# K projections one slot later, and a rounded context in two buffers written earlier by GpSimd

### What does this kernel compute?

```python
q = jnp.einsum('bpm,hmd->bphd', fp8_round(query_input), fp8_round(W_Q)) + b_Q
k = jnp.einsum('bpm,hmd->bphd', fp8_round(key_input), fp8_round(W_K)) + b_K
v = jnp.einsum('bpm,hmd->bphd', fp8_round(value_input), fp8_round(W_V)) + b_V
scores = jnp.einsum('bqhd,bkhd->bhqk', q, k) / attn_scale
scores = jnp.where(causal[None, None], scores, jnp.float32(IGNORE))
pattern = jax.nn.softmax(scores, axis=-1)
z = jnp.einsum('bkhd,bhqk->bqhd', v, pattern)
out = jnp.einsum('bqhd,hdm->bqm', z, W_O) + b_O
```

### What does the change do?

The K projections of pairs 2 to 7 move from step 3 of a pair to step 4, in which they stand behind the scores of units 10 and 11 and the transposes of unit 4. ScalarE and VectorE read them a step later as well. The rounded context gets a second buffer, so that even and odd sequences alternate; GpSimd writes it in steps 46 to 49, a quarter each, in place of two quarters each in steps 52 and 53, and no longer waits for this round's last V projection.

```diff
 TABLE_OWN = ([(2 * TT * p + 1, "V", p + 1) for p in range(PAIRS - 1)]
-             + [(2 * TT * p + n, job, p + 2) for p in range(PAIRS - 2) for n, job in ((3, "K"), (6, "Q"))])
+             + [(2 * TT * p + n, job, p + 2) for p in range(PAIRS - 2) for n, job in ((4, "K"), (6, "Q"))])
...
-        cq_s, x1qT_s = view(0, DC, SEQ, dt=BF16), view(0, DC, SEQ, dt=BF16)
+        cq_even, x1qT_s = view(0, DC, SEQ, dt=BF16), view(0, DC, SEQ, dt=BF16)
         EARLY = used[0]
         x1q_s = view(0, TT, DIM, dt=FP8)
+        cq_odd = view(0, DC, SEQ, dt=BF16)
...
+        def rounded_context(batch):
+
+            return cq_odd if batch % 2 else cq_even
...
-                    last = mm(B6, wK[:, k, p * P:(p + 1) * P], cq_s[:, k, :], start=k == 0, stop=k == DC - 1)
+                    last = mm(B6, wK[:, k, p * P:(p + 1) * P], rounded_context(r.i + (p < 2))[:, k, :], start=k == 0, stop=k == DC - 1)
...
-                        last = mm(B7[:, t * P:(t + 1) * P], cq_s[:, k, t * P:(t + 1) * P], wV[:, k, p * P:(p + 1) * P],
+                        last = mm(B7[:, t * P:(t + 1) * P], rounded_context(r.i + (p < 1))[:, k, t * P:(t + 1) * P], wV[:, k, p * P:(p + 1) * P],
...
                 if n == 0:
                     po.wait_ge(g_ca, at(r.i, 1, 2))
                     if r.own:
-                        po.wait_ge(p7, r.number("V", PAIRS - 1) + 1)
-                signal(G.tensor_tensor(quarter(cq_s, n), quarter(cT_s, n), quarter(qm_s, n), ALU.subtract), n, g_cq)
+                        po.wait_ge(p7, r.number("vTk") + 1)
+                signal(G.tensor_tensor(quarter(rounded_context(r.i + 1), n), quarter(cT_s, n), quarter(qm_s, n), ALU.subtract), n, g_cq)
...
-                    if r.ahead and u in (52, 53):
-                        context_subtract(r, 2 * u - 104)
-                        context_subtract(r, 2 * u - 103)
+                    if r.ahead and u in range(46, 50):
+                        context_subtract(r, u - 46)
```

### What does the profiler show before the change?

The page is one execution under the profiler, slowest core; times in us unless marked ns, Lnnn a source line. Parts: engine busy times, 40 slices in busy tenths (PEclk is TensorE's granted clock), DMA queues, the critical chain, the costliest instruction groups (busy, mean ns, idle before and its releaser), DMA issues.

```text
span 1502.6 us, 27935 instructions
## 1 busy us (share of the span) xinstructions
PE 1295.6 (86%) x8082; PEld 858.6 (57%) x8159; DVE 1049.4 (70%) x3195; ACT 671.8 (45%) x1771; POOL 678.0 (45%) x933
## 2 busy tenths in 40 slices
PE   4489899899899899899899898842999999999980
PEld 2266576576576576576576565442566665666650
DVE  5778767767767767767767767687566666666656
ACT  1166656656656656656656656522112112121210
POOL 2135425425425424524534524305466666666654
PEclk9689999999999999999999999965999999999995
DMA  4300000000000001001001000463132222322327
GB/s 158 99 2 15 29 29 15 29 29 15 29 30 15 29 9 35 29 2 43 29 1 43 2 1 30 163 230 120 36 49 45 46 48 43 49 43 48 47 41 227
DMA packets 58268, 74.46 MB, mean 50 GB/s; under 512 B 9104, under 2 KB 45456, under 8 KB 57776
## 3 DMA queue, kind: packets, MB, share of 16 engines
q1 hardware_dynamic: 42096, 54.21, 10.7%
q0 software_dynamic: 16064, 18.93, 7.8%
HBM read 51.06 MB, written 22.05 MB: 49 GB/s over the span
## 4 chain that ended last, share of the span: by engine, by line
PE 65%; DVE 17%; ACT 8%; issue 7%; DMA 2%; POOL 1%; SPq 0%; DVEq 0%; POOLq 0%; ACTq 0%
PE PS L700 16%; PE PS L633 10%; PE PS L723 7%; PE PS L617 7%; PE PS L544 6%; ACT arena L790 5%; PE PS L607 4%; DVE arena L987 3%; PE PS L534 2%; ACT w3L L766 2%; PE PS L479 2%; PE PS L714 2%; PE PS L505 2%; PE PS L471 2%; DVE w3H L996 1%
## 5 line engine op out<-in xcount | busy, mean ns | idle before, releaser
L1371 POOL TENSOR_SCALAR arena<-arena 128x512 f32<-128x512 f32 (+3 forms) x512 | 277.3, 546 | 414.4 <-DVE arena L992 411.1
L790 ACT ACTIVATE arena<-arena 128x512 f32<-128x512 f32 (+3 forms) x512 | 285.4, 558 | 158.4 <-DVE arena L987 154.3
L700 PE MATMUL PS<-arena 128*128 x572 | 271.3, 597 | 0.7 <-DVE arena L1240 0.7
L987 DVE CUSTOM_DVE_ANT_0 arena<-PS,cst 128x512 f32<-128x512 f32 (+3 forms) x512 | 243.6, 476 | 9.9 <-PE PS L607 9.8
L617 PE MATMUL PS<-cst,arena 128*128 128x128 f32 x1280 | 224.7, 288 | 19.1 <-ACT arena L809 10.5
L607 PE MATMUL PS<-w3L 64*128 64x512 f32 (+3 forms) x1536 | 190.2, 353 | 12.5 <-DVE arena L987 12.1
L617 PEld LDWEIGHTS PS<-cst,arena 128*128 128x128 f32 x1280 | 142.2, 143 | 101.1 <-issue 47.1
L871 ACT ACTIVATE hTH<-PS 128x512 fp32r<-128x512 f32 x71 | 42.4, 597 | 323.8 <-PE PS L714 323.8
L1410 POOL DMA_INDIRECT sum_rows<-arena,scatter_l x71 | 114.7, 1616 | 116.3 <-DVE arena L1264 110.1
L633 PE MATMUL PS<-arena 128*64 128x512 f32 (+3 forms) x1024 | 154.8, 443 | 8.9 <-DVE w3L L902 8.1
L809 ACT ACTIVATE arena<-PS 128x512 f32<-128x512 f32 (+3 forms) x256 | 110.2, 430 | 112.6 <-PE PS L617 112.6
(11 more groups left out here) (158 smaller groups left out, 2146.9 us busy)
## 6 DMA issues: line engine op xcount, KB each, us to landing
arena<-in_xT SPq DMA_DIRECT2D x8, 512.0 KB, 3.7
arena<-in_cT SPq DMA_DIRECT2D x8, 512.0 KB, 4.7
arena<-in_x SPq DMA_DIRECT2D x8, 512.0 KB, 3.9
x_rows<-arena SPq DMA_DIRECT2D x8, 512.0 KB, 3.0
sum_rows<-arena SPq DMA_DIRECT2D x8, 512.0 KB, 4.1
arena<-in_W3T SPq DMA_DIRECT2D x1, 4096.0 KB, 15.4
arena<-in_W1T SPq DMA_DIRECT2D x4, 1024.0 KB, 18.7
arena<-in_b SPq DMA_DIRECT2D x2, 2048.0 KB, 10.8
```

The costliest lines, as they stand in the source:

```text
L700: last = mm(PS[:, bank + h, :], xgT[:, h, k * P:(k + 1) * P], w_e[:, k * FF:(k + 1) * FF], start=k == 0, stop=k == DC - 1)
L790: A(prob[:, b, 0:n], prob[:, b, 0:n], ACT.Exp, bias=smin[:, b:b + 1], scale=-1.0, accum_out=ssum[:, b:b + 1]).then_inc(a_e, 1)
L987: V.tensor_tensor_reduce(prob[:, b, 0:n], PS[:, score_bank(r, u), 0:n], cst[:, C_MASK + SEQ - n:C_MASK + SEQ], 1.0, 3.0 * FAR, ALU.add, AL ...
L1371: G.tensor_scalar(prob[:, b, 0:n], prob[:, b, 0:n], sinv[:, b:b + 1], 1.0, ALU.mult, ALU.mult).then_inc(g_n, 1)
```

### How long did it take before?

| | |
|---|---|
| time, median of 3 | 1507.03 us (1506.61 to 1507.78) |
| profiled execution | 1504.39 us, its span 1502.6 us |
| granted TensorE clock, mean | 0.949 |
| TensorE matmul, busy | 1295.6 us (86%) |
| VectorE, busy | 1049.4 us (70%) |
| ScalarE, busy | 671.8 us (45%) |
| GpSimd, busy | 678.0 us (45%) |
| one middle round, 447.9 to 564.0 us | 116.10 us: TensorE 108.26, VectorE 84.79, ScalarE 71.68, GpSimd 48.58 |

### What was expected?

TensorE was taken to bound the attention rounds, busy 108.26 of 116.10 us in one. Gains and losses by pair summed to +0.55 us a round, about +4 us over seven or eight rounds, to 1511 us; predicted 1510.5, range 1497 to 1518.

### What happened to the run time?

Slower: a run takes 1.8% more time than it did.

The changed kernel took 1535.12 us (median of 6 runs, 1531.32 to 1537.44), beside 1507.76 us for the kernel before in the same sessions. The ratio is 1.0176, with a 95% interval of 1.016 to 1.0193: about 27 us slower. The span of its profiled execution is 1535.6 us; before it was 1502.6 us, so the traces differ by 33.0 us. The profiled execution of the changed kernel was the longest of its six (1537.44 us).

What follows compares the result with a forecast made beforehand.

Steps and rivals of the forecast that it cites:

- The removed waits come back elsewhere: TensorE at the K projections: most of the 13.9 us for bank 6 and 6.1 us for GpSimd was expected back elsewhere.
- The way to the other side: Q finds bank 6 free in time as VectorE runs earlier; 20 us go, giving 1487 us; chance of faster 0.28.
- Pair 4 loses 0.8 us a round, pair 5 some 0.2 by the K move: Pair 4 has no wait to absorb K's read and Q about 0.85 us later; pair 5's ScalarE and VectorE chain is already late.
- Pair 0 gains 0.35 us, as an output product stands behind K; pairs 1 to 3 stay, as long products stand between K and Q: Per round: pair 0 gains 0.35 us; pairs 1 to 3 keep their time, with 1 to 2 us products between K and Q.
- The context part gains 0.1 us a round: At K of pair 0, 0.1 of 0.9 us counted as gain, since busy ScalarE holds up Q just behind it.

### Why was the prediction wrong?

The prediction was 1510.5 us (1497 to 1518); the kernel took 1535.12 us. **The main cause is the new place of the K projections**: with that alone the kernel took 1524.66 us against 1506.74. That is some 18 us, of the 27 that the whole change cost. In the new step both K and, above all, its readout stand behind other work, and the Q projection, which needs the same PSUM bank, waits 29.8 us over the run for VectorE's rest of K, in place of 2.8. The rest comes from GpSimd's new steps for the rounded context: with the context part alone, K back in its old step, the kernel took 1519.6 us, 13 more than before. By themselves the two parts cost 31 us, together 27, so they do not simply add. A round was forecast to lose 0.55 us and lost 4.30 in the trace.

- *The removed waits come back elsewhere.* Right. The 13.9 us in front of K fell to 2.4 and the 6.1 us for GpSimd to nothing. The waits of the scores for the row minimum rose from 12.1 to 30.9 us, since K had only filled that time. The way to the other side, that Q finds its bank free in time and the kernel takes 1487 us, did not come: with the K move alone Q waited 29.8 us.
- *Pair 4 loses 0.8 us a round, pair 5 some 0.2 by the K move.* Right for pair 4, which lost 0.76 us with the K move alone; pair 5 lost 0.07, a third of the forecast. In pair 4 ScalarE reads K behind the exponential of the next unit, and Q waits 0.88 us there. In pair 5 the wait is longer (1.09 us) but falls in a chain that was late anyway.
- *Pair 0 gains 0.35 us, as an output product stands behind K; pairs 1 to 3 stay, as long products stand between K and Q.* Wrong, and this is the first step that failed. The K move alone cost pair 0 0.85 us, pair 1 0.50 and pair 3 0.39; only pair 2 stayed. A long product between K and Q does keep TensorE busy, but VectorE reads that product out first. K's rest stands in its list behind the readout of the output product of K's own step. Before, that was the product of step 3, and the one of step 4 still ran ahead of Q; now it is the one of step 4, the last long product ahead of Q. K's rest became late by the very product that I took for its cover. The kernel before in pair 0 (L915 is the readout of an output product, L902 K's rest, L527 Q):

```profile
536.33 0.42 DVE L915 TENSOR_TENSOR arena<-PS,arena 128x256 f32<-128x256 f32 x1 [1.98 <-PE PS L544]
...
536.95 0.75 DVE L902 SCALAR_TENSOR_TENSOR w3L<-PS,arena,w3L 128x512 fp32r<-128x512 f32 x1
...
541.53 0.38 PE L527 MATMUL PS<-arena 128*128 128x512 bf16 x1
```

  The changed kernel, where the same three are L920, L907 and L532, and L771 is ScalarE's copy of K:

```profile
555.80 0.68 ACT L771 ACTIVATE w3L<-PS,arena 128x512 fp32r<-128x512 f32 x1
...
558.41 0.42 DVE L920 TENSOR_TENSOR arena<-PS,arena 128x256 f32<-128x256 f32 x1 [3.48 <-PE PS L549]
...
559.42 0.74 DVE L907 SCALAR_TENSOR_TENSOR w3L<-PS,arena,w3L 128x512 fp32r<-128x512 f32 x1
...
560.31 0.59 PE L532 MATMUL PS<-arena 128*128 128x512 bf16 x2 [0.60 <-DVE w3L L907]
```

  Before, K's rest was done 3.8 us ahead of Q. Now ScalarE is done with K at 556.48, but VectorE has stood idle for 3.48 us in front of the output product (L920) and takes K's rest only at 559.42; Q waits 0.60 us for it. Pair 3 is the same with another product, and Q waits 0.52 us. In pair 1 Q does not wait, but comes 0.43 us later behind the moved K. There the late rest of K stands ahead of the layer norm's rows in VectorE's list, and the transposes that need these rows come later too and still wait 0.84 us (0.77 before).

  With K read out in its own step, all else as in the changed kernel, the time was 1526.23 us in place of 1535.12, and Q's waits for K's rest fell from 29.9 to 14.0 us. Pair 0 fell from 21.79 to 21.04 us, still 0.09 above the kernel before, so the gain of 0.35 did not come there either. Pair 1 fell from 14.87 to 14.49, and its transposes waited 0.45 us. Of the 2.49 us lost a round in pairs 0, 1, 3 and 4 this gave back 1.53. Another 0.39, in pair 3, stayed as a wait for a copy of VectorE that K's rest now held up. The remaining 0.57 go with K's later place on TensorE.
- *The context part gains 0.1 us a round.* Wrong: with it alone a round lost 1.44 us. The mechanism at K of pair 0 was right: with the second buffer alone the 6.1 us for GpSimd went and Q waited 8.6 us for ScalarE in place of 2.8, and the kernel took 1506.15 us against 1506.69. What failed is that the new steps were taken to be free. GpSimd's subtractions in steps 46 to 49 run beside VectorE's rounding of the rows to 8 bits, whose median rose from 403 to 700 ns, in the stretch where VectorE was busy for 3.87 of 4.00 us already. The four roundings of a round took 2.57 us in place of 1.80, and pair 5 grew by 1.00 us. Put back to steps 52 and 53, the rounding took 402 ns and the loss was gone; with steps 50 to 53, which meet only the second half of it, the kernel took 1512.24 us. The Trainium skill, SBUF — State Buffer, section "Who interferes with whom", says that GpSimd and VectorE's operations in a two-port mode, which a tensor_scalar from SBUF to SBUF can enter, lock each other out of a shared port pair. The trace agrees, 403 against 700 ns, while VectorE's reads out of PSUM keep their length (0.75 us for K's rest in both). In which mode the rounding runs no run here shows.
- *The clock was left out.* TensorE's granted clock fell at the end of pair 5, from 2.4 to 1.2 GHz, in two of seven rounds of the profiled execution before. With the K move alone it fell in three, with the context part alone in all seven, with the context written in steps 50 to 53 in four, and with the second buffer alone in two again. So GpSimd's new steps bring the added falls. The windows of the changed kernel (columns: stretch, its length, busy time of PE, PEld, DVE, ACT and POOL with counts, granted clock, DMA share, GB/s):

```profile
508.80:519.20 10.40, 7.81 (x58) 4.47 (x58) 8.76 (x33) 5.81 (x18) 5.40 (x9) 1.00 0.00 0
519.20:522.10 2.90, 2.03 (x14) 1.37 (x14) 2.90 (x11) 2.47 (x6) 2.38 (x6) 0.90 0.03 8
522.10:525.80 3.70, 3.70 (x18) 1.44 (x18) 1.17 (x7) 1.09 (x4) 1.59 (x3) 0.62 0.83 281
525.80:535.30 9.50, 7.55 (x67) 5.35 (x66) 7.24 (x26) 7.59 (x21) 2.61 (x5) 1.00 0.00 1
```

```profile
521.50:524.90 3.40, 3.40 (x12) 1.29 (x12) 1.77 (x9) 1.62 (x6) 1.68 (x4) 0.50 0.73 240
```

```profile
508.80:521.50 12.70, 9.23 (x70) 5.56 (x71) 11.06 (x41) 7.76 (x24) 7.70 (x13) 1.00 0.01 2
...
748.00:760.70 12.70, 9.22 (x70) 5.54 (x71) 11.06 (x41) 7.75 (x24) 7.69 (x13) 1.00 0.01 1
```

```profile
761.10:773.00 11.90, 9.93 (x82) 6.65 (x83) 8.66 (x33) 8.85 (x26) 4.24 (x8) 1.00 0.27 90
```

  TensorE was busy for 7.81 of 10.40 us; then the granted clock was 0.50, the level of 1.2 GHz, from 521.5 to 524.9, and the weighted sum took 3.74 us in place of 2.38. The last row is pair 6 of the one round in which the clock stayed up: it took 11.80 us, as long as before the change. What decides whether the clock falls is not shown: in the 12.70 us ahead of the fall TensorE was busy for 9.23 us, and in the same stretch of the round without a fall for 9.22. Before the change pair 6 was slowed in two of seven rounds, by 0.5 and 0.7 us; in the changed kernel in six of seven, by 1.2 to 1.8 us. On average over rounds this is 1.05 us of the 4.30 that a round lost.

  With the context part alone all seven rounds had a fall, but pair 6 lost only 0.47 us. In its round at 505.2 us the fall came 3.0 us ahead of pair 6, so that little of it was left there, and pair 6 took 11.97 us. In the changed kernel it came 0.6 us ahead (521.5, with pair 6 from 522.1), and pair 6 took 13.17 us.

### What carries over to other kernels?

A product moved on TensorE takes its readout along: look up behind what its readout stands in each reading engine's list, and what those entries wait for. A long product between two users of a PSUM bank covers nothing if the same engine must read it out first. And before work is moved to an idle stretch of GpSimd, look at what VectorE does from SBUF to SBUF there.

### What did the runs show of the hardware?

- The same tensor_scalar of 128x256 from f32 to 8 bits took 403 ns (median) where GpSimd's added subtractions were not beside it and 700 ns where they were; the four of a round took 1.80 and 2.57 us. GpSimd's subtraction hardly changed: 738 and 749 ns.
- With 0.77 us a round added to VectorE's roundings in pair 5, the granted TensorE clock fell there in seven of seven rounds in place of two. Pair 6 lost 0.47 us on average with the context part alone, and 1.05 with the K move as well. It took 11.80 us, as before, in the one round of the changed kernel without a fall. Which rounds were hit varied within one execution.
- The clock's part does not simply add up: pair 6 took 12.00 us before, 12.11 with the K move alone, 12.47 with the context part alone and 13.05 with both. What the fall costs pair 6 goes by how much of it comes after pair 5 ends.
